# Gathering the rows of an expert block five blocks ahead instead of four

**Profile.** The page is one execution under the profiler, slowest core; times in us unless marked ns, Lnnn a source line. Parts: engine busy times, 40 slices in busy tenths (PEclk is TensorE's granted clock), DMA queues, the critical chain, the costliest instruction groups (busy, mean ns, idle before and its releaser), DMA issues. The chain is left out here.

```text
span 3929.5 us, 60766 instructions
## 1 busy us (share of the span) xinstructions
PE 2935.7 (75%) x15652; PEld 2347.6 (60%) x15653; DVE 2072.6 (53%) x4349; ACT 1085.7 (28%) x2483; POOL 925.1 (24%) x704
## 2 busy tenths in 40 slices
PE   3366656544777775995699879997985995897796
PEld 2133333323666655993355679996885884697785
DVE  5799998985565546446634431113366223545322
ACT  1023344431333211331122213332431222342221
POOL 0000000006876550331000023331000663000463
PEclk9798787766888785998999789998996997997998
DMA  2432333334444325663144466664663775275677
GB/s 77 168 98 93 129 134 134 134 117 113 110 103 96 82 69 214 183 186 97 60 148 141 153 202 179 186 177 142 205 208 119 186 188 162 73 248 176 157 188 203
DMA packets 310655, 573.29 MB, mean 146 GB/s; under 512 B 65156, under 2 KB 239944, under 8 KB 292904
## 3 DMA queue, kind: packets, MB, share of 16 engines
q1 hardware_dynamic: 220488, 475.15, 36.0%
q0 software_dynamic: 73216, 88.13, 11.8%
q10 hardware_dynamic: 16800, 8.20, 0.9%
HBM read 423.15 MB, written 151.00 MB: 146 GB/s over the span
## 5 line engine op out<-in xcount | busy, mean ns | idle before, releaser
L2420 ACT ACTIVATE blk_hidT<-blk_h,blk_w 128x128 f32<-128x128 f32 x1152 | 329.3, 368 | 866.8 <-PE blk_h L2378 866.8
L2378 PE MATMUL blk_h<-blk_xT,blk_w 128*128 128x128 f32 x4608 | 554.9, 277 | 0.0
L2378 PEld LDWEIGHTS blk_h<-blk_xT,blk_w 128*128 128x128 f32 x4608 | 537.9, 194 | 0.5
L2388 PE MATMUL blk_y<-ffn_w,blk_hidT 128*128 x2304 | 530.2, 379 | 0.0
L2342 POOL DMA_INDIRECT blk_xg<-xn,gidx x200 | 196.2, 981 | 1324.3 <-POOLq L68 1146.3
L806 PE MATMUL cnt_acc<-cnt_hot_cell,cnt_hot_src 125*128 x1216 | 301.5, 406 | 256.0 <-DVE cnt_hot_cell L913 254.7
L2453 DVE TENSOR_TENSOR blk_y<-blk_y,ffn_b 128x256 f32<-128x256 f32 x200 | 84.9, 424 | 722.1 <-PE blk_y L2388 718.3
L2353 POOL DMA_INDIRECT xres<-blk_y,sidx x200 | 317.1, 1585 | 582.0 <-DVE blk_y L2456 389.0
L2388 PEld LDWEIGHTS blk_y<-ffn_w,blk_hidT 128*128 128x128 f32 x2304 | 422.6, 190 | 49.9 <-issue 0.7
L1515 POOL DMA_INDIRECT att_got<-feat,att_index x272 | 388.9, 1430 | 154.9 <-issue 84.4
L806 PEld LDWEIGHTS cnt_acc<-cnt_hot_cell,cnt_hot_src 125*128 x1216 | 135.9, 112 | 414.4 <-issue 371.7
(11 more groups left out here) (401 smaller groups left out, 3915.5 us busy)
## 6 DMA issues: line engine op xcount, KB each, us to landing
blk_w<-in_L_w1b SPq DMA_DIRECT2D x88, 1028.0 KB
blk_w<-in_L_w1b SPq DMA_DIRECT2D x112, 514.0 KB
layer_block<-adj SPq DMA_DIRECT2D x50, 832.0 KB, 4.6
adj<-cnt_strip SPq DMA_DIRECT2D x25, 1600.0 KB, 7.1
adjT<-cnt_counts SPq DMA_DIRECT2D x25, 1600.0 KB, 10.5
layer_block<-adj SPq DMA_DIRECT2D x50, 768.0 KB, 4.3
layer_block<-adjT SPq DMA_DIRECT2D x25, 832.0 KB, 4.7
layer_block<-adjT SPq DMA_DIRECT2D x25, 768.0 KB, 4.3
```

The source lines that it names most:

```text
L2378: ins = e.matmul(h_ps[s][c // 4][:, (c % 4) * 128:(c % 4 + 1) * 128], w1[:, s4, h * F + c * 128:h * F + (c + 1) * 128], xT[:, s, h, :], st ...
L2388: ins = e.matmul(y_ps[s][:, 0:D], hidT[:, s, c, :], w2[:, bass.ds(x_, 1), c, :].rearrange("p a f -> p (a f)"), start=c == 0, stop=c == FC - 1)
L2420: e.activation(hidT[:, s, c, :], h_ps[s][c // 4][:, (c % 4) * 128:(c % 4 + 1) * 128], func, bias=w1[:, s4, H * F + c:H * F + c + 1]).then_ ...
```

**Old kernel.**

| what | before |
|---|---|
| median of 3 runs | 3928.68 us |
| profiled execution, its own time | 3931.27 us |
| its span | 3929.5 us |
| granted TensorE clock, mean of the span | 0.864 |
| PE busy / PEld busy | 2935.7 us (75%) / 2347.6 us (60%) |
| DVE / ACT / POOL busy | 2072.6 / 1085.7 / 925.1 us |
| gathers (POOL, L2342) | x200, 981 ns each to issue, 2.7 / 4.5 / 8.4 us to landing (min / median / max) |
| scatters (POOL, L2353) | x200, 1585 ns each to issue |
| PE waits on a gather, 1555 to 1800 us (layer 0) | 12.4 us, 2 times, longest 11.7 |
| the same, 2420 to 2680 us (inside layer 1) | none |
| the same, 3050 to 3312 us (layer 2) | 15.8 us, 30 times, longest 1.2 |
| the same, 3672 to 3895 us (layer 3) | 16.0 us, 29 times, longest 1.4 |

**Computes.**

```python
gate_scores = x @ Wg + bg
_, idx = jax.lax.top_k(gate_scores, K)                 # K = 2; layer 0 takes the best expert alone
mask = jax.nn.one_hot(idx, E, dtype=x.dtype).sum(axis=-2)
h = jax.nn.gelu(jnp.einsum('td,edh->teh', xf, W1) + b1[None], approximate=False)
y = jnp.einsum('teh,ehd->ted', h, W2) + b2[None]
out = jnp.einsum('ted,te->td', y, mf)                  # x = x + out
```

**Modification.** The gathers of the first five blocks are issued before the loop instead of the first four, and the gather in the turn of block b is that of block b+5 instead of b+4. The four buffers and the wait in `gather` stay: the gather of block b+5 waits until block b+1 is transposed.

```diff
-                    for b in range(B4):
+                    for b in range(B4 + 1):
                         gather(b)
                     for b in range(NB):
-                        if b + B4 < NB:
-                            gather(b + B4)
+                        if b + B4 + 1 < NB:
+                            gather(b + B4 + 1)
                         e.wait_ge(y_made, b + 1)
                         if b >= WAYS:
                             e.wait_ge(scattered[b % WAYS], 16 * (b // WAYS))
```

**Forecast.** The prediction took a gather loop over three blocks to bound layers 2 and 3, and TensorE after the change. 24 us in layer 3 and about as much in layer 2, 48 cut to 42, gave 3887 us, range 3877 to 3906.

**Outcome.** The edit saved 1.2% of the run time.

| what | before | after |
|---|---|---|
| median of 4 runs each | 3927.28 us (3920.16 to 3930.49) | 3882.88 us (3878.63 to 3885.51) |
| ratio, 95% interval | | 0.9884 (0.9873 to 0.9896) |
| span of the profiled execution | 3929.5 us | 3883.8 us |
| granted TensorE clock, mean of the span | 0.864 | 0.863 |
| PE / POOL busy | 2935.7 / 925.1 us | 2924.2 / 921.9 us |

The kernel is faster by 44.4 us. The same instructions run; only GpSimd's order differs.

What follows compares the result with a forecast made beforehand.

Steps and rivals of the forecast that it cites:

- What bounded the stage: Expert stages of layers 2 and 3: a loop through the gathers takes three block times, 4.18 us a block against TensorE's 3.73.
- That GpSimd waits for nothing new: Gather issued one block earlier: block b+1 is already transposed by then, so GpSimd does not wait longer.
- The sum: Layers 2 and 3: 54 x 0.45 = 24 us less in layer 3, about the same in layer 2.
- Layers 0 and 1: Their wider products hardly wait on gathers, so nothing was taken for them.
- The 6 us taken off for denser traffic: DMA busy share rises from 0.71 to about 0.8, gathers and weights land later; 48 us cut to 42.

**Why the prediction was right.**

The main cause of the 44.4 us is shown. In layers 2 and 3 the gather of a block, issued only when an earlier block's result had been made and its scatter issued, closed a loop of about 13 us over three block times. In the chain of waits before, two such loops in layer 3, each from one gather to the next (start us, us, what):

```profile
3691.41 4.98 DMA blk_xg<-xn,gidx
...
3704.56 5.03 DMA blk_xg<-xn,gidx
...
3717.63 4.84 DMA blk_xg<-xn,gidx
```

TensorE needs 3.73 us for a block, so three blocks (11.2 us) were shorter than the loop. Of the thirteen loops in the chain from 3691 to 3872 us, nine took 12.3 to 13.2 us; the other four, 15.9 to 16.9 us, held a fourth block, and the mean over the layer's blocks was 4.18 us. Issued one block earlier, the loop spans four blocks (14.9 us of TensorE's work) and no longer binds: a block takes 3.73 us. That is 0.45 us less in 54 blocks, 24 us in each of the two layers.

- **What bounded the stage.** The prediction put the chain through the gathers. That held: with the gathers only three blocks ahead in these layers the kernel took 4202.6 us against 3926.7 us before, and the chain showed the loop piece by piece, 13.6 us for two blocks. With four ahead but the gather issued in front of the scatter, which shortens the loop instead of spreading it over more blocks, it took 3882.1 us and ran at 3.73 us a block.
- **That GpSimd waits for nothing new.** The prediction said that the transposes of block b+1, on which the earlier gather waits, are done before the result that releases the scatter in front of it. After the start of a stage it held: the list of waits inside layer 3 has no wait of a gather on the transposes. Over the whole trace this wait is 16.8 us in 7 times, against 11.5 us in 4; all 7 lie at the starts of stages, one more than before in each of layers 1, 2 and 3, and no stage became longer by it.
- **The sum.** 24 us in layer 3 and about as much in layer 2 were forecast; 23.4 and 23.7 us were measured in the two layers' stretches of the trace, 24.1 from block 1 to block 55.
- **Layers 0 and 1.** Nothing was taken for them. With five ahead in layers 2 and 3 alone the kernel took 3877.5 us, the whole gain. With the change in all layers, the stretch of layers 0 and 1 took 1161.7 us before and 1161.3 after.
- **The 6 us taken off for denser traffic.** This is the one term that was not there. The prediction let gathers and weights land later under denser traffic and cost TensorE time. The DMA share rose from 0.76 to 0.86 between 3670 and 3840 us, inside layer 3 (0.8 was forecast from 0.71, a mean with idle parts of the stage in it), and TensorE was still busy in all of these 170 us. The forecast of 42 us was therefore a little low against 47.1 us in the two layers of the profiled execution. That it lies so close to the 44.4 us between the medians is partly luck: the interval of the ratio allows a gain of 41 to 50 us, so the run times alone do not tell 42 us from 48.

The loop's longest single piece is the gather's landing. Counted from the start of its issue, a gather of 128 KB (131,072 bytes) landed after 2.7 us at best and 4.5 us in the median before the change. The Trainium skill, page "DMA: Bandwidth & Descriptors", section "Anatomy of one DMA — SWDGE (gpsimd) path", gives about 2.0 us fixed plus the bytes over 436 GB/s, an estimate of 2.3 us for these bytes. The shortest gather in the trace is near it, and the median of 4.5 us, behind an adding scatter and beside the weight loads, is well above.

**What to carry to other kernels.**

A prefetch in a program-ordered queue is a closed loop when it stands behind a wait for a result: add up the loop (issue, landing, the work up to that result), divide it by the blocks that it spans, and compare it with the busiest engine's own time for a block. Where it is longer, issue the prefetch one block earlier if the buffer is free by then, or move it in front of the other work of that queue; either gave the whole gain here, with the same four buffers. Once the loop is shorter than that, the busiest engine bounds the stage, here TensorE, busy in all of a 170 us stretch. How close the loop may come to that time was not measured.

**What the runs showed of the hardware.**

Long waits cost TensorE twice, in the wait and in a slower clock behind it. With the gathers three blocks ahead in layers 2 and 3, the granted clock from 4000 to 4150 us was 0.87 of full speed, against 1.00 in layer 3 before and after. Busy time of PE, PEld, DVE, ACT and POOL, then clock, DMA share, GB/s:

```profile
4000.00:4150.00 150.00, 101.23 (x572) 92.37 (x572) 27.68 (x66) 25.15 (x88) 56.62 (x44) 0.87 0.47 115
```

The timeline of the same kernel shows where: behind a wait of 3.97 us the sixteen matmuls of the first product took 3.44 us, and those of the next block, behind no wait, 1.95 us (start us, us, engine, instruction, and in brackets the idle time before and what ended it).

```profile
4001.87 0.61 PE L2367 MATMUL blk_xT_ps<-ident,blk_xg 128*128 128x128 f32 x2 [3.97 <-DMA blk_xg<-xn,gidx]
...
4002.28 3.44 PE L2379 MATMUL blk_h<-blk_xT,blk_w 128*128 128x128 f32 x16
...
4007.50 1.95 PE L2379 MATMUL blk_h<-blk_xT,blk_w 128*128 128x128 f32 x16
```

The granted clock (third column from the right) was 0.55 of full speed during nearly all of the first, near the lower of the two levels, 1.2 and 2.4 GHz, and 1.00 during the second:

```profile
4002.40:4005.70 3.30, 3.30 (x18) 3.30 (x18) 0.42 (x1) 0.00 (x0) 0.63 (x1) 0.55 0.43 76
4007.50:4009.40 1.90, 1.90 (x19) 1.90 (x18) 1.11 (x3) 0.00 (x0) 0.00 (x0) 1.00 0.60 160
```

The waits of up to 1.4 us for a gather before the change left the clock in layer 3 at 1.00. The Trainium skill, page "TensorE: Matmul & The Clock Gate", section "Loop structure matters more than you think", warns of this loop shape, a wait for a DMA in front of matmuls, after which the engine runs at its lower clock; the trace agrees, with waits of about 4 us.

The landing of a gather varied with the order of issue, and the cause is open. In layer 3, from 3670 to 3830 us, its median was 4.5 us before the change, where each gather follows a scatter by 0.30 us, and 3.1 us with the gather moved in front of that scatter, though the DMA share was higher there (0.86 against 0.76 from 3670 to 3840 us). A scatter just ahead is not enough to delay it: with the gathers three blocks ahead each also follows a scatter by 0.30 us, and of two neighbours one landed after 3.9 us (issued at 4025.37) and the next after 2.8 us (issued at 4029.21); the median from 3960 to 4150 us was 2.9 us, at a DMA share of 0.47.
